# Attention steps: an early table load, a looser bank wait, and the spreading of the values shared among SyncE, ScalarE and GpSimd

**Profile.** One profiled execution on the slowest core, in us unless ns is written; L12 is line 12 of the kernel. 1 busy time (PEld: TensorE's weight loads), 2 busy tenths in 40 slices (PEclk: granted clock), 3 DMA queues, 4 the chain that ended last, 5 costly groups with the idle time before them and its releaser, 6 DMA issues. The chain is left out here.

```text
span 329.7 us, 4958 instructions; the slowest of 8 cores (325.2 to 329.7 us)
## 1 busy us (share of the span) xinstructions
PE 280.0 (85%) x1810; PEld 199.4 (60%) x1810; DVE 234.5 (71%) x402; ACT 159.0 (48%) x320; POOL 108.2 (33%) x81
## 2 busy tenths in 40 slices
PE   8998769799899998777655687979898989899997
PEld 7456659688756753443222247658877567677665
DVE  0759999692568879999999984275816586469651
ACT  1859986700177667754444531545262146342120
POOL 1000000000025999959999912512300460000000
PEclk9959979989995699997999997999999999999999
DMA  6856950000004998496995000010000010000000
GB/s 141 209 96 164 229 141 29 26 27 2 0 0 67 205 231 215 118 202 152 197 248 128 0 0 0 0 21 13 0 3 0 0 22 10 0 1 2 0 0 27
DMA packets 19367, 24.11 MB, mean 73 GB/s; under 512 B 6567, under 2 KB 16062, under 8 KB 19216
## 3 DMA queue, kind: packets, MB, share of 16 engines
q1 hardware_dynamic: 18336, 23.58, 31.2%
q10 hardware_dynamic: 1008, 0.24, 0.4%
HBM read 23.00 MB, written 0.33 MB: 71 GB/s over the span
## 5 line engine op out<-in xcount | busy, mean ns | idle before, releaser
L1262 POOL TENSOR_TENSOR mb_bu<-mb_du,mb_b_row 128x864 f32<-128x864 f32 x31 | 61.6, 2020 | 3.9 <-DVE mb_du L1288 3.9
L1074 PE MATMUL mb_ps_y<-mb_prod,ident 128*128 128x512 f32 (+1 forms) x88 | 38.5, 564 | 21.5 <-DVE mb_prod L1313 21.3
L1305 DVE TENSOR_TENSOR_SCAN mb_hs<-mb_hs,mb_bu 128x864 f32<-128x864 f32 x22 | 42.9, 1948 | 1.0 <-ACT mb_hs L1192 1.0
L1074 PEld LDWEIGHTS mb_ps_y<-mb_prod,ident 128*128 128x128 f32 x88 | 15.7, 195 | 43.1 <-DVE mb_prod L1313 31.7
L432 PE MATMUL tok_ring<-tok_wts,tok_stem_pt 120*32 120x432 f32 (+1 forms) x240 | 37.0, 580 | 2.3 <-DVE tok_wts L669 2.3
L433 PE MATMUL tok_ring<-tok_wts,tok_stem_pt 120*32 120x144 f32 (+1 forms) x240 | 34.8, 305 | 0.0
L1192 ACT ACTIVATE mb_hs<-mb_free,mb_a_neg 128x288 f32<-128x288 f32 x48 | 20.1, 472 | 23.9 <-DVE mb_prod L1313 20.9
L801 POOL TENSOR_TENSOR R<-R,mb_x 96x576 f32<-96x576 f32 x1 | 1.4, 1402 | 89.5 <-ACT mb_x L781 89.5
L433 PEld LDWEIGHTS tok_ring<-tok_wts,tok_stem_pt 120*32 120x32 f32 (+1 forms) x240 | 28.0, 118 | 3.5
L669 DVE TENSOR_TENSOR tok_wts<-tok_wts,tok_coords_b 120x2880 f32<-120x2880 f32 (+3 forms) x12 | 25.9, 2159 | 0.4
L1192 ACT ACTIVATE mb_hs<-mb_delta,mb_a_neg 128x288 f32<-128x288 f32 x48 | 21.6, 492 | 8.4 <-DVE mb_prod L1313 6.5
(11 more groups left out here) (414 smaller groups left out, 584.2 us busy)
## 6 DMA issues: line engine op xcount, KB each, us to landing
mb_c_row<-bc_scratch SPq DMA_DIRECT2D x31, 144.0 KB, 7.6
mb_b_row<-bc_scratch SPq DMA_DIRECT2D x30, 144.0 KB, 7.7
tok_coords_b<-offset_scratch SPq DMA_DIRECT2D x7, 540.0 KB, 8.1
w_exp_w<-in_e_w SPq DMA_DIRECT2D x6, 384.0 KB
tok_w_dcn<-in_dcn_w SPq DMA_DIRECT2D x1, 1152.0 KB, 8.8
w_mlp_w<-in_ffn_w SPq DMA_DIRECT2D x2, 576.0 KB
tok_patches<-in_patches SPq DMA_DIRECT2D x6, 168.0 KB, 4.2
w_inp_w<-in_in_w SPq DMA_DIRECT2D x1, 576.0 KB
```

What stands on the lines that cost most here:

```text
L1074: last = pe.matmul(ps_y[:, at_cols], ident[:], flat(x)[:, at_cols], start=n == 0, stop=n == UNITS - 1)
L1262: pool.tensor_tensor(bu[n % RING][:], du[d][:], b_row[n % ROW_RING][:].unsqueeze(1).to_broadcast([P, DT, TOK]), ALU.mult).then_inc(bu_done, 1)
L1305: dve.tensor_tensor_scan(o, a, x, 0.0, ALU.mult, ALU.add).then_inc(scan_done, 1)
```

**Timings so far.**

| what | us |
|---|---|
| median of 3 runs | 329.67 (329.66 to 334.87) |
| the profiled execution's own time | 331.01 |
| its span, slowest core (core 0) | 329.7 |
| spans of the 8 cores | 325.2 to 329.7 |
| first attention, first value product to first merge (core 0) | 212.9 to 231.4 |
| second attention, first value product to first residual sum (core 0) | 262.4 to 278.2 |

**Task.**

```python
# first attention (in _L0_ffn_ref)
scores = sigmoid(normed @ Wr + br)                  # the lowest ranks use attention, the rest the mixer
q, k, v = heads(normed @ Wq + bq), heads(normed @ Wk + bk), heads(normed @ Wv + bv)
ctx = softmax(q @ k.T / sqrt(dh)) @ v
w = scores / (sum(scores, axis=1, keepdims=True) + 1e-06)
pooled = einsum('bl,bld->bd', w, normed)
mix_out = (normed + scores[..., None] * pooled[:, None, :]) @ Wm + bm
merged = where(attn_mask[..., None], ctx @ Wo + bo, mix_out)
...
# second attention (_L1_attn_ref)
q, k, v = heads(x @ w_qkv.T)
q, k = rope(q * scale), rope(k)
out = softmax(q @ k.T) @ v @ w_proj.T + b_proj
```

**Modification.**

`attention` gets five edits, which act in both calls but for the last. ScalarE's program there begins with a load of the table that has the exponential. The six transfers of each half are shared out anew: SyncE issues four; of the first half ScalarE issues two, of the second half GpSimd issues two, with a semaphore of their own that the weighing of pair 2 waits for. ScalarE issues none for the second half. GpSimd's two stand in its program right behind its masks. In the second attention, the value products wait for two rotated banks instead of four.

```diff
@@ -83,6 +83,7 @@
 B_ROW = 32
 XP = B_ROW + 2 * N_STATE
 FAR = 1e30
+EXP_LN = "natural_log_exp_and_others"
 RING = 4
 HS_RING = 2
 ROW_RING = 8
@@ -906,7 +907,6 @@
         YCOLS = DT * TOK
         delta1 = free[:, 0:YCOLS].rearrange("p (k t) -> p k t", t=TOK)
         S, UNITS = N_STATE, 2 * N_STATE
-        EXP_LN = "natural_log_exp_and_others"
         pooled = [n for n in range(UNITS - POOL_LAG) if n % 3 == 1]
         own = [n for n in range(UNITS) if n not in pooled]
 
@@ -1404,6 +1404,7 @@
         ps_c, ps_t = [c0, v0], [t0, v1]
         kb_pool, kb_dve, v_copied = m.sems("kb_pool kb_dve v_copied")
         v_in = [m.sem(f"v_in{u}") for u in range(2)]
+        v_in_pool = m.sem("v_in_pool")
         qk_mm, top_done, sub_done, exp_done, rden_done = m.sems("qk_mm top_done sub_done exp_done rden_done")
         p_turned, p_copied, v_mm, pv_mm, cx_done, c_turned, c_copied = m.sems(
             "p_turned p_copied v_mm pv_mm cx_done c_turned c_copied")
@@ -1435,14 +1436,18 @@
                 wait_all(pool, after["k"][h])
                 mask_keys(pool, h, p, kb_pool)
 
-        def spread_values(queue, half, i):
+        def spread_values(queue, half, moves, sem=None):
 
             queue.wait_ge(v_copied, half + 1)
-            at = 4 * half + i
-            for r in range(H3):
+            for r, i in moves:
+                at = 4 * half + i
                 queue.dma_start(vals.spread[r * POS:(r + 1) * POS, at:at + 3:2, r].rearrange("t i g x -> t i (g x)"),
                                 vals.plain[i * ROW_B:i * ROW_B + POS, 2 * half:2 * half + 2, r].rearrange(
-                                    "t p g x -> t p (g x)")).then_inc(v_in[half], 16)
+                                    "t p g x -> t p (g x)")).then_inc(sem or v_in[half], 16)
+
+        @run_on(nc.gpsimd)
+        def _(pool):
+            spread_values(pool, 1, [(1, 1), (2, 1)], v_in_pool)
 
         @run_on(nc.sync)
         def _(sp):
@@ -1450,7 +1455,7 @@
             for half in range(2):
                 if half == 1 and then_sync:
                     then_sync(sp)
-                spread_values(sp, half, 0)
+                spread_values(sp, half, [(0, 0), (1, 0), (2, 0), (0, 1)])
 
         @run_on(nc.tensor)
         def _(pe):
@@ -1498,7 +1503,9 @@
             def weigh(p, u):
                 if p == 0:
                     warm_up(pe, c0, ident, 2)
-                pe.wait_ge(v_in[p // 2], 16 * 2 * H3)
+                pe.wait_ge(v_in[p // 2], 16 * (2 * H3 - 2 * (p // 2)))
+                if p == 2:
+                    pe.wait_ge(v_in_pool, 16 * 2)
                 pe.wait_ge(p_copied, p + 1)
                 if p == 1:
                     pe.wait_ge(v_copied, 1)
@@ -1560,11 +1567,12 @@
                     last = act.activation(ctxT[0:DH, :, at:at + POS], turned[:, :, top_row:top_row + POS], ACT.Copy)
                 last.then_inc(c_copied, 1)
 
+            act.preload_act_table_set(EXP_LN)
             act.wait_ge(vals.set_up, 2)
             wait_all(act, after["values"])
             copy_values(0)
-            spread_values(act, 0, 1)
-            skewed([exps, copy_p, None, copy_c], [(0, lambda: copy_values(1)), (1, lambda: spread_values(act, 1, 1))])
+            spread_values(act, 0, [(1, 1), (2, 1)])
+            skewed([exps, copy_p, None, copy_c], [(0, lambda: copy_values(1))])
             tail_act(act)
 
         @run_on(nc.vector)
@@ -2036,7 +2044,7 @@
     attention(
         nc, ctx, "aat", ident, kmask["k"], vals, (k[:, 0, :], k[:, 1, :]), q, normT, w, DH, ctxT,
         {"mask": kmask.ready, "k": ([(turned[0], 1)], [(turned[1], 1)]), "q": [(turned[2], 1), (turned[3], 1)],
-         "banks": [(copied, 4), (sin_done, 4)], "values": values_free},
+         "banks": [(copied, 2), (sin_done, 2)], "values": values_free},
         None, [(0, 0), (1, 0), (1, 1), (1, 2), (1, 3)], [(0, 1), (0, 2), (0, 3)], None, None, 5, project_tail)
 
     @run_on(nc.gpsimd)
```

**Outcome.** Slower: a run takes 0.93% more time than it did.

The changed kernel takes 334.26 us (median of 13 runs, 331.18 to 350.06), the kernel before 329.67 us. The ratio of the two is 1.0093, with a 95% interval of 1.0064 to 1.0122, so the change costs 0.9%, about 3.1 us (0.0093 x 329.67). The ratios here leave out executions in which part of the chip ran at a visibly lower clock than the rest; medians hold them, which is why 334.26 lies above 329.67 x 1.0093 = 332.7, and the profile of the first experiment (329.37 us, where the median of its kernel is 329.33) is of one left out.

What follows compares the result with a forecast made beforehand. Both attentions were taken as short chains bounded by whichever engine comes last at each step, not by busy shares. +1.6 us in the first and -1.6 us in the second cancel: 329.7 us, range 327.2 to 332.5.

Steps and rivals of the forecast that it cites:

- the exponential and the copy of the second half's values: First attention, ScalarE: earlier table load and one 0.79 us issue fewer bring both about 1.7 to 2.0 us earlier.
- GpSimd's product: First attention: 1.41 us product, behind the copy and two issues, ends near 221.6; VectorE stands still about 1.1 us.
- dear issues: First attention: GpSimd issues at 1.5 us each instead of 0.79 would make VectorE's wait 2.5 us.
- +1.6 us: First attention: loss taken for VectorE's wait on GpSimd's late product, between 1.1 and 2.5 us.
- -1.6 us: Second attention: gain taken from the new order, from three partly overlapping savings.
- three reasons: Second attention: GpSimd's later bias sum up to 0.94 us, an ACT issue gone 0.79, looser bank wait about 0.6.
- the looser bank wait: Second attention: it starts the values about 0.6 us earlier.
- the mask that the merge awaits moves with it: First attention: the mask ahead of the merge shifts along with VectorE's wait of about 1.1 us.
- no change beyond 2%: Whole kernel: time stays within 2% of before, chance 0.92; faster by over 2% 0.03, slower 0.05.
- slow case: Both attentions, ahead of weighing the second half: GpSimd takes some 4 us per issue, giving about 337 us.

Runs made afterwards that it cites:

- the first experiment: The changed kernel with GpSimd's product moved ahead of its two transfer issues in the first attention; median 329.33 us, ratio to the kernel before 0.9972.

**Why the prediction was wrong.**

The main cause: the first attention's product on GpSimd stands behind the two new issues, so TensorE stands still for 2.86 us in one piece, and its granted clock falls to 0.5, that is 1.2 GHz, in that gap or within 1.7 us behind it, on all 8 cores. Two runs bear this out. With the product put ahead of the issues, and everything else as changed, the ratio to the kernel before went from 1.0093 to 0.9972 (0.9948 to 0.9996). With the product left late but the gap filled by eight filler matmuls, it went to 0.9957 (0.9908 to 1.0007). Each ratio is to the kernel before run beside it.

Step by step (distances are from VectorE's copy of q in the first attention, on the slowest core of each profile, unless said otherwise):

- The prediction had the exponential and the copy of the second half's values 1.7 to 2.0 us earlier, from the table load and one issue taken off ScalarE. The first exponential started at 4.49 us (215.56 - 211.07) and at 6.44 before (219.45 - 213.01): 1.95 us earlier, right. The copy ended at 5.73 us (216.80 - 211.07) and at 7.37 before (220.38 - 213.01): 1.64 us earlier, just under the range.
- It had GpSimd's product end about 1.1 us after VectorE wants it, or 2.5 with dear issues, and took +1.6 us. The two issues were cheap, 1.38 us in all where 1.58 was reckoned. VectorE read the product at 9.18 us (220.25 - 211.07), 7.48 before (220.49 - 213.01): 1.70 us late, not 1.1. With the clock at full on all cores, the late product makes the first attention 19.47 us long, and with the product first it is 17.77: 1.70 us again. Against the undisturbed cores of before (18.29 to 18.43) the loss is +1.1 us.
- It had -1.6 us for the second attention: 1.28 us were measured, on each of the 8 cores (20.88 to 19.60). The size is near, but two of its three reasons were not needed: with GpSimd's two issues back on ScalarE and GpSimd's bias sum back at its early time, the second attention took 19.51 to 19.52 us. The third, the looser bank wait, shows as values copied 0.68 us earlier. The table load, which the prediction counted in the first attention alone, stood right ahead of the first exponential here too; that exponential came 1.60 us earlier. How the 1.28 us divides between the two was not separated. So the near size is in part luck.
- **The step that failed** is that +1.6 us is all that the first attention loses, because "the mask that the merge awaits moves with it". That sum prices VectorE's wait at full clock, and leaves out what TensorE does meanwhile: it stands still, and then runs at half clock. VectorE's marking of the positions that use attention, from which the mask is made, did move by 1.2 us only (13.14 to 14.36), but the first merge by 2.4 (18.43 to 20.86): from marking to merge it took 6.50 us, where it took 5.29 before and 5.11 with the gap filled. Over the 8 cores the clock adds 1.4 to 4.7 us to the 19.47, and up to 1.5 us more on the way to the second attention. Without it the sum would have held: +1.1 - 1.28 = -0.2 us.
- Before, the clock fell on five cores too, so averaged over the 8 cores of the two profiles the first attention went from 20.4 to 22.3 us only, +1.8. That this is near +1.6 is luck, and the time follows the slowest core: the longest first attention went from 22.61 to 24.13 us, with 1.5 more behind it.
- The forecast of no change beyond 2% came true as a class, 0.9% slower, but the time lies above the range given (327.2 to 332.5 us), by 1.8 us in the median and by 0.2 going by the ratio, through a term that the prediction lacked. Its slow case, 4 us an issue on GpSimd, did not happen.

The granted clock was there to be read beforehand. In the kernel before, TensorE stood still for the first exponential for 1.72 to 1.86 us on all 8 cores, and 5 of them then ran at 0.5 for part of the first attention (21.34 to 22.61 us instead of 18.3 to 18.4). On core 1 of the kernel before, the end of that gap, and the stretch behind it:

```profile
215.07 0.55 PE L1494 MATMUL fat_ps_p<-ident,fat_prob 100*108 100x100 f32 x4 [1.73 <-ACT fat_prob L1541]
```

```profile
216.00:218.00 2.00, 2.00 (x13) 1.28 (x10) 1.38 (x5) 0.24 (x1) 1.27 (x2) 0.50 0.15 32
```

The Trainium skill, page "TensorE: Matmul & The Clock Gate", section "What's actually happening", says that a gate lets through either half or all of the clock's pulses, by how busy the array has recently been. These traces agree: 1.00 and 0.50 are the only levels granted in them.

Not every part of the loss is settled. In the changed kernel's first profile a second fall of the clock, behind the second attention, lengthened the rest of the kernel by 1.4 to 4.8 us on 3 of 8 cores, the slowest (333.6 us) among them; in its second profile it did so on none. But a core without that second fall took 332.7 us, 3.0 above the slowest core of before (329.7). With the short gaps there filled, the rest of the kernel stayed at 51.4 to 51.6 us on all cores and the kernel was still 1.0059 (1.0037 to 1.0080). And with the product put ahead of the issues the second fall came on 5 of 8 cores of the profiled execution, yet that kernel is not slower than before. So the first attention's fall suffices for a loss; how much of the 0.93% is the second fall's, and what decides on which cores it comes, stays open. Holding the product back in the kernel before, with no transfer moved, cost nothing that could be measured (0.9983, 0.9934 to 1.0032): TensorE stands still there in two gaps, 1.86 and 1.01 us, apart from each other. So the late product hurt only in the changed kernel, where the first of these gaps is gone and one long one is left. That the early table load is what brings this about was not tested by itself.

**What to carry to other kernels.**

When a transfer issue moves to another engine, look at what stands behind it in that engine's order: a cheap issue that must wait for data takes everything behind it along, so put independent work ahead of the wait. When a step of a chain comes earlier, ask where the idle time goes; here the late product gave two stops of TensorE, 1.86 and 1.01 us, in the kernel before, but one of 2.86 in the changed kernel, and there its granted clock, not the wait, set the price. Read the granted clock on every core, and where a wait cannot be removed, try filling it: here eight filler matmuls kept the clock at 1.00 in the first attention on all cores.

**What was not expected of the hardware.**

- A transfer of 19.1 KB from SBUF to SBUF cost GpSimd 0.62 to 0.77 us of its time, no more than SyncE (0.78 us) or ScalarE (0.81 us) in the median, and landed 1.8 to 2.2 us after its issue. The Trainium skill, page "DMA: Bandwidth & Descriptors", section "Anatomy of one DMA — SWDGE (gpsimd) path", gives a fixed cost of about 2.0 us for one such transfer; the trace agrees.
- A tensor_scalar of 96x8 on VectorE, 0.17 us elsewhere, took 1.87 us beside GpSimd's second issue and its product, and ended at 219.98, where the product ended at 219.94. The Trainium skill, page "SBUF — State Buffer", section "SBUF: two separate sides", says that VectorE and GpSimd share a pair of ports that, for some of VectorE's instructions, one of them holds for a whole instruction while the other stands; the trace agrees in that both end together. The issue alone does not do it: with the product made ahead of the issues, the same instruction took 0.17 us beside the second issue, on all 8 cores.
- The first attention of the changed kernel took between 20.86 and 24.13 us on cores that do the same work and have the same gap of 2.86 us: what differed is when the clock fell (from 10.96 to 13.68 us after the copy of q; the gap ends at 12.00) and how long it stayed low.
- Over all profiles, where the longest stop of TensorE in the first attention was 1.2 us or less, the clock fell in it on none of 24 cores (the product first, the issues on ScalarE, or the gap filled); at 1.7 to 1.9 us on 8 of 16 (the kernel before, and with the product held back); at 2.86 us on 24 of 24.
